# Routing split into single steps between VectorE's other work, with all engines' orders laid out anew

### What is the reference?

```python
x = x + self_attention(layernorm(x))          # 16 heads, heads by plain reshape (N, 16, L, 16), softmax over axis 2
x = x + cross_attention(layernorm(x), ctx)    # 16 heads, mask |i - j| <= 64, softmax over keys
h = layernorm(x).reshape(-1, 256)
probs = softmax(h @ router_w.T)               # 8 experts
topk_vals, topk_idx = top_k(probs, 2)
topk_w = topk_vals / (topk_vals.sum(-1) + 1e-6)
out = sum over the two of (expert_out[topk_idx] + probs[topk_idx]) * topk_w   # expert_out = h @ expert_weights
x = x + out
```

### Which lines change?

VectorE's `route()` falls apart into the calls `route_total` to `route_done`, one for each dependent step (the assignments of `stepped(n)` are those of the old chain); the waits for `base_ready` and `second_scaled`, which stood before the first step, now stand before the last but one. `statistics` no longer aggregates; `aggregate` is a call of its own. The lists of calls of all engines and the table of banks are in a new order. The arithmetic is the same. The small moves on SyncE (the load of the context goes behind the relayout of K1), GpSimd (`deviation3` first, `clear_operands` behind `residual2`) and in the second half of ScalarE's list are left out here.

```diff
 BANK_USERS = [
-    ("f0", EXPERTS, 4), ("turn_ctx", CROSS, 1), ("f1", EXPERTS, 3), ("f2", EXPERTS, 6), ("f3", EXPERTS, 2),
-    ("s0", SELF, 5), ("s1", SELF, 0), ("f4", EXPERTS, 3), ("f5", EXPERTS, 1), ("turn_h2", CROSS, 4),
-    ("f6", EXPERTS, 2), ("f7", EXPERTS, 4), ("o2", ROUTE, 6), ("k2", CROSS, 3), ("s2", SELF, 4),
-    ("q2", CROSS, 2), ("s3", SELF, 5), ("s4", SELF, 3), ("s5", SELF, 1), ("v2", CROSS, 0),
-    ("turn_h3", ROUTE, 4), ("s6", SELF, 6), ("turn_h1", PROJECT, 5), ("logits", ROUTE, 2), ("s7", SELF, 4),
-    ("k1", PROJECT, 0), ("q1", PROJECT, 6), ("c0", CROSS, 3), ("c1", CROSS, 5), ("c2", CROSS, 4),
-    ("t0", CROSS, 1), ("c3", CROSS, 0), ("c4", CROSS, 2), ("t1", CROSS, 3), ("v1", PROJECT, 1),
-    ("t2", CROSS, 5), ("c5", CROSS, 4), ("attended", CROSS, 6), ("c6", CROSS, 0), ("t3", CROSS, 3),
-    ("turn_o1", SELF, 2), ("t4", CROSS, 5), ("c7", CROSS, 1), ("t5", CROSS, 3), ("o1", SELF, 4),
-    ("t6", CROSS, 2), ("t7", CROSS, 1), ("turn_r", CROSS, 2),
+    ("f0", EXPERTS, 4), ("f1", EXPERTS, 5), ("turn_ctx", CROSS, 6), ("s0", SELF, 3), ("f2", EXPERTS, 1),
+    ("s1", SELF, 2), ("f3", EXPERTS, 0), ("turn_h2", CROSS, 5), ("s2", SELF, 4), ("k2", CROSS, 6),
+    ("o2", ROUTE, 3), ("f4", EXPERTS, 2), ("s3", SELF, 1), ("q2", CROSS, 3), ("f5", EXPERTS, 5),
+    ("s4", SELF, 2), ("s5", SELF, 3), ("f6", EXPERTS, 0), ("v2", CROSS, 4), ("turn_h3", ROUTE, 1),
+    ("f7", EXPERTS, 6), ("turn_h1", PROJECT, 0), ("s6", SELF, 4), ("s7", SELF, 5), ("logits", ROUTE, 3),
+    ("k1", PROJECT, 6), ("c0", CROSS, 1), ("c1", CROSS, 2), ("q1", PROJECT, 0), ("c2", CROSS, 4),
+    ("t0", CROSS, 1), ("c3", CROSS, 3), ("c4", CROSS, 5), ("t1", CROSS, 6), ("v1", PROJECT, 2),
+    ("c5", CROSS, 0), ("attended", CROSS, 1), ("t2", CROSS, 4), ("c6", CROSS, 3), ("turn_o1", SELF, 6),
+    ("t3", CROSS, 2), ("c7", CROSS, 5), ("t4", CROSS, 4), ("o1", SELF, 6), ("t5", CROSS, 4), ("t6", CROSS, 2),
+    ("t7", CROSS, 3), ("turn_r", CROSS, 6),
 ]
...
@@ -736,24 +736,24 @@
 
 
                 high_ctx()
+                scale_second(0)
                 high_o2()
-                scale_second(0)
-                scale_second(1)
                 self_exps(0)
                 high_h2()
-                scale_second(2)
-                scale_second(3)
                 self_exps(1)
                 high_k2()
+                scale_second(1)
                 self_exps(2)
                 high_q2()
+                scale_second(2)
                 self_exps(3)
+                self_exps(4)
+                self_exps(5)
                 high_h3()
-                self_exps(4)
                 high_h1()
-                self_exps(5)
+                scale_second(3)
+                self_exps(6)
                 router_exps()
-                self_exps(6)
                 self_exps(7)
                 high_k1()
                 high_q1()
...
 
-            def statistics(k, g, source, ready):
+            def statistics(k, source, ready):
                 for b in range(PAIR):
                     last = nc.vector.bn_stats(stats[k][:, b, :], source[:, b, :])
                 last.then_inc(ready, 1)
+
+            def aggregate(k, g, ready):
                 wait_alone(dve, ready, g + 1)
                 for b in range(PAIR):
                     last = nc.vector.bn_aggr(moments[k][:, b, :], stats[k][:, b, :])
@@ -904,13 +906,10 @@
                             in1=y[:, 0, :], op0=ALU.mult, op1=ALU.add).then_inc(first_summed, 1)
 
                 STEPS = 18
-                done = [0]
-
-                def step(ins):
-
-                    done[0] += 1
-                    ins.then_inc(r_step, 1)
-                    dve.wait_ge(r_step, STEPS * gr + done[0])
+
+                def stepped(n):
+
+                    dve.wait_ge(r_step, STEPS * gr + n)
...
-                def route():
-
-                    if not active(i, ROUTE):
-                        return
-                    dve.wait_ge(r_exped, gr + 1)
-                    wait(dve, base_ready, gr)
-                    wait(dve, second_scaled, EX * gr)
...
-                    assert done[0] == STEPS, done
-                    nc.vector.tensor_copy(r_key[:, :, 0:1], r_c[:, :, 0:1]).then_inc(routed, 1)
+                def route_total():
+
+                    if active(i, ROUTE):
+                        dve.wait_ge(r_exped, gr + 1)
+                        nc.vector.reciprocal(r_rsum[:], r_sum[:]).then_inc(r_step, 1)
+
+                def route_share():
+
+                    if active(i, ROUTE):
+                        stepped(1)
+                        nc.vector.tensor_tensor(r_p[:], r_exp[:], wide(r_rsum[:], EX), ALU.mult).then_inc(r_step, 1)
+
+                def route_top(j):
+
+                    if active(i, ROUTE):
+                        stepped(2 + 6 * j)
+                        nc.vector.tensor_reduce(r_top[:, :, j], (r_p, r_rest)[j][:], AX.X, ALU.max).then_inc(r_step, 1)
+
...
+                def route_spread():
+
+                    if active(i, ROUTE):
+                        stepped(16)
+                        nc.vector.tensor_tensor(r_wh[0][:], r_hot[0][:], wide(r_w[:, :, 0], EX), ALU.mult)
+                        nc.vector.tensor_tensor(r_wh[1][:], r_hot[1][:], wide(r_w[:, :, 1], EX), ALU.mult)
+                        nc.vector.tensor_tensor(r_pw[:], r_top[:], r_w[:], ALU.mult).then_inc(r_step, 1)
+
+                def route_sum():
+
+                    if active(i, ROUTE):
+                        stepped(17)
+                        wait(dve, base_ready, gr)
+                        wait(dve, second_scaled, EX * gr)
+                        nc.vector.tensor_reduce(r_bias[:], r_pw[:], AX.X, ALU.add)
+                        nc.vector.tensor_tensor(r_c[:], r_wh[0][:], r_wh[1][:], ALU.add).then_inc(r_step, 1)
+
+                def route_done():
+
+                    if active(i, ROUTE):
+                        stepped(18)
+                        nc.vector.tensor_copy(r_key[:, :, 0:1], r_c[:, :, 0:1]).then_inc(routed, 1)
...
 
 
                 sum_first(0)
-                low_o2()
                 self_max(0)
                 low_ctx()
                 self_max(1)
+                low_o2()
                 statistics1()
                 low_h2()
                 sum_first(1)
+                self_max(2)
+                self_invert(0)
+                add_x2()
+                aggregate1()
+                statistics_x2()
+                aggregate_x2()
                 sum_first(2)
-                sum_first(3)
-                add_x2()
-                self_invert(0)
-                self_max(2)
+                low_k2()
                 self_invert(1)
-                low_k2()
-                normalize3()
                 self_max(3)
-                self_max(4)
                 low_q2()
                 self_invert(2)
+                self_max(4)
+                normalize3()
+                self_max(5)
+                sum_first(3)
                 normalize1()
                 split_first()
-                self_max(5)
-                low_h3()
                 self_invert(3)
-                self_max(6)
                 add_v2()
                 self_invert(4)
+                low_h3()
+                self_max(6)
                 low_h1()
+                self_invert(5)
+                self_max(7)
                 router_max()
-                self_max(7)
-                self_invert(5)
-                route()
+                route_total()
                 cross_max(0)
                 self_invert(6)
+                route_share()
                 self_invert(7)
+                route_top(0)
                 cross_max(1)
+                low_k1()
                 copy_w_row()
-                low_k1()
                 cross_max(2)
+                route_equal(0)
+                low_q1()
                 cross_max(3)
                 cross_max(4)
-                low_q1()
+                route_key(0)
                 copy_turned(1)
                 cross_max(5)
+                add_v1()
                 cross_max(6)
-                add_v1()
                 copy_turned(3)
                 low_o1()
+                route_place(0)
+                route_hot(0)
                 cross_max(7)
+                route_rest()
+                route_top(1)
+                route_equal(1)
                 copy_turned(5)
+                add_x1()
+                statistics_x1()
+                invert_r()
+                aggregate_x1()
+                route_key(1)
+                route_place(1)
+                copy_turned(7)
+                route_hot(1)
+                route_norm()
+                route_invert()
+                route_weights()
                 split_later()
                 lay_k1()
-                invert_r()
-                copy_turned(7)
-                add_x1()
+                route_spread()
+                route_sum()
+                route_done()
                 divide_o2()
                 normalize2()
...
 
```

(142 more changed lines are left out.)

### What did one profiled run look like?

How to read it: one execution, slowest core, us unless ns; L and a number is a source line. 1 busy time by engine, 2 the same in 40 slices (tenths; PEclk the granted TensorE clock), 3 DMA queues, 4 the chain that set the end, 5 groups by cost and what they waited for, 6 DMA issues and landing times.

```text
span 831.7 us, 21096 instructions
## 1 busy us (share of the span) xinstructions
PE 715.3 (86%) x5954; PEld 587.8 (71%) x5954; DVE 666.6 (80%) x2519; ACT 603.3 (73%) x2610; POOL 210.8 (25%) x296
## 2 busy tenths in 40 slices
PE   0367888989898998989898999989898999988677
PEld 0346676868677786868787777878687777767456
DVE  7757788897978888897979788897979788776643
ACT  2465878696969788796969778786969788783632
POOL 7001112314131232314131232314131232214032
PEclk9778999999999999999999999999999999989598
DMA  7514332231423332231423333231413333201100
GB/s 190 163 35 137 87 103 78 78 110 39 113 73 89 101 88 79 84 103 40 112 63 89 101 88 91 81 95 47 112 56 89 101 88 90 72 19 46 45 13 13
DMA packets 79337, 68.68 MB, mean 83 GB/s; under 512 B 12984, under 2 KB 79296, under 8 KB 79296
## 3 DMA queue, kind: packets, MB, share of 16 engines
q1 hardware_dynamic: 79296, 68.20, 29.4%
HBM read 13.38 MB, written 4.19 MB: 21 GB/s over the span
## 4 chain that ended last, share of the span: by engine, by line
PE 58%; DVE 19%; ACT 12%; issue 7%; POOL 2%; SPq 1%; DMA 1%; DVEq 0%; POOLq 0%; ACTq 0%
PE bank L1324 21%; ACT space L589 10%; PE bank L1198 9%; PE bank L1271 6%; PE bank L1186 5%; PE bank L1287 4%; PE bank L1176 4%; PE bank L1227 3%; PE bank L1259 3%; DVE bank L880 2%; DVE nmax L827 2%; DVE h L821 1%; PE small L1245 1%; DVE q_split L803 1%; DVE space L889 1%
## 5 line engine op out<-in xcount | busy, mean ns | idle before, releaser
L589 ACT ACTIVATE space<-bank,nmax 128x128 f32<-128x128 f32 x1024 | 367.6, 416 | 41.9 <-DVE nmax L880 23.8
L589 ACT ACTIVATION_READ_ACCUMULATOR space<-bank,nmax 128x1 f32 x1024 | 258.7, 255 | 0.0
L1324 PE MATMUL bank<-w_experts,turned_h 128*128 128x512 f32 x768 | 199.0, 403 | 0.0
L1324 PEld LDWEIGHTS bank<-w_experts,turned_h 128*128 128x128 f32 x768 | 140.2, 191 | 27.8
L880 DVE CUSTOM_DVE_ANT_0 bank<-bank,mask 128x128 f32<-128x128 f32 x512 | 131.8, 324 | 13.3 <-PE bank L1259 12.2
L661 ACT ACTIVATE space<-bank,r_c 128x256 f32<-128x256 f32 x128 | 55.1, 472 | 85.8 <-PE bank L1324 71.4
L515 POOL TENSOR_TENSOR space<-space 128x256 f32<-128x256 f32 x128 | 95.0, 742 | 75.9 <-ACT space L661 61.4
L1271 PE MATMUL bank<-ident,space 128*128 128x128 f32 x512 | 86.9, 302 | 14.6 <-ACT space L589 14.6
L827 DVE TENSOR_REDUCE nmax<-bank 128x4 f32<-128x512 f32 x128 | 85.5, 679 | 10.9 <-PE bank L1227 10.9
L536 POOL TENSOR_TENSOR o<-v,w_tok 128x512 f32<-128x512 f32 x16 | 17.0, 1060 | 288.6 <-DMA w_tok<-w_row 288.6
L1271 PEld LDWEIGHTS bank<-ident,space 128*128 128x128 f32 x512 | 60.7, 151 | 32.0 <-ACT space L589 21.9
(11 more groups left out here) (116 smaller groups left out, 1214.2 us busy)
## 6 DMA issues: line engine op xcount, KB each, us to landing
qs<-q_split SPq DMA_DIRECT2D x192, 128.0 KB, 2.4
ks_in<-k_split SPq DMA_DIRECT2D x96, 128.0 KB, 2.4
ks<-k_split SPq DMA_DIRECT2D x96, 128.0 KB, 2.4
x_in<-in_x SPq DMA_DIRECT2D x16, 256.0 KB, 2.7
c_in<-in_ctx SPq DMA_DIRECT2D x16, 256.0 KB, 3.0
out<-space SPq DMA_DIRECT2D x16, 256.0 KB, 2.2
space<-in_L_ffn_expert_weights SPq DMA_DIRECT2D x3, 512.0 KB, 7.2
w_tok<-w_row SPq DMA_DIRECT2D x64, 4.0 KB
```

Source lines behind the costliest of these rows:

```text
L589: last = nc.scalar.activation(e[:, u % SLOTS, hh, b, :], scores[:, col:col + P], ACT.Exp, bias=nmax[:, u, hh * PAIR + b:hh * PAIR + b + 1] ...
L1324: last = nc.tensor.matmul(bank[:, bank_of(f"f{f}"), :], turned_h3[:, xp, c, b * TOK:(b + 1) * TOK], WE[:, wp, c, col:col + 2 * D], start=( ...
```

### What were the times without the change?

| what | value |
|---|---|
| median of three runs | 834.68 us |
| the profiled execution, its span | 833.52 us, 831.7 us |
| busy over the span: PE (TensorE), DVE (VectorE), ACT (ScalarE), POOL (GpSimd) | 715.3, 666.6, 603.3, 210.8 us |
| 350 to 575 us: PE busy in five stretches of 45 us | 41.52 to 42.18 us each (one from 395 us: 42.18) |
| 350 to 395 and 395 to 440 us: granted TensorE clock | 1.00 and 0.96 of full |
| 710 to 755, 755 to 800, 800 to 831 us: PE busy | 39.70, 35.33, 21.52 us |
| the same three: granted TensorE clock | 0.92, 0.81, 0.83 |
| chain that ended last, by engine | PE 58%, DVE 19%, ACT 12%, issue 7% |

### What was predicted before the run?

The prediction took TensorE to pace the steady part: 1.3 us net from waits plus 0.2 from the clock, over eleven iterations 16.5 us, plus 2 us in partly filled ones, 834.7 - 18.5 = 816 us, range 800 to 833.

### What happened to the run time?

Run time went down by 3.9%.

The changed kernel takes 801.96 us (median of four runs, 800.09 to 804.16) against 834.23 us before (four runs), a ratio of 0.9614 with a 95% interval of 0.9586 to 0.9643: 32.3 us faster. The profiled execution spans 798.3 us, 33.4 us less than the 831.7 us before.

A forecast was written before the change was run, and what follows sets the result against it.

The forecast's parts named there:

- TensorE paces the steady part: Between 350 and 575 us TensorE is busy about 41.9 of each 45 us and idles about 3.2 us a period.
- the wait for reciprocals behind the routing block: Self attention's weight sums wait for VectorE's reciprocals, 1.9 us a period; the change was to take 1.5 off.
- Laid between other work, a step costs VectorE half: Routing steps on VectorE: about half of 0.2 us each, giving VectorE about 2 us a period back.
- 0.4 us a period off the waits for exponentials: TensorE's waits for ScalarE's exponentials, 0.7 us a period before, were to shrink by 0.4.
- the sum of 1.3 us by named waits: Net per period: 1.5 off reciprocals and 0.4 off exponentials, with 0.6 given back to new waits.
- 0.2 us a period from the clock: The clock falls to 0.96 in about every second stretch; fewer pauses were to give 0.2 us a period back.
- Eleven full periods at 1.5 us, 16.5 us: Gain of the full iterations: 1.5 us a period over eleven of them, 16.5 us.
- Only 2 us at the ends: Partly filled iterations: routing steps nearly alone, TensorE waits on chains that stay as long; only 2 us gained.
- The strongest way to slower: Late routing before ScalarE's base, or self attention's scores behind K1's relayout, costs TensorE 2 us a period beyond the gain: 845 us.

### Why was the prediction right on the direction and half of the size?

**The main cause.** The change gains 32.3 us, in two places. About 23 us come from the iterations up to the fourteenth group's routing, whose period fell from 46.58 to 44.73 us, and need two things at once. With the routing alone split, in the old order, the kernel took 846.2 us at a period of 47.6 us, 12 us more than before; with all new orders and the routing in one block, 837.0 us at 47.1 us, 3 us more than before; with both, 802.0 us at 44.73 us. About 16 us come from the last two iterations with routing, and about 6 us are lost again at the start. Half of the 16 us is the residual, norm and turn ahead of the last router, which now run behind expert products; undone, that costs 8.1 us (810.0 us). The other half, 8.7 us, lies in the two cross attention stretches, where TensorE no longer waits 2.68 and 3.40 us for the relayout of Q2 and the mean granted clock rose from 0.84 to 0.90 and from 0.61 to 0.74; this was read from the traces and not tested by a run.

**TensorE paces the steady part, and the wait for reciprocals behind the routing block is the one to take away: right.** It was 9.2 us in five stretches of 45 us and has left TensorE's waits. Putting the block back into the changed kernel made it 2.26 us at each pass and the period 47.1 us.

**Laid between other work, a step costs VectorE half, so VectorE gets about 2 us a period back, and that shortens the period: wrong as a mechanism.** Counted from each routing instruction's start to the start of VectorE's next instruction, the 22 of them took 4.2 us in the block and 4.5 us in the changed kernel. Some did cost 0.1 instead of 0.2 us, but many still stand behind one another, and one took 1.2 us. VectorE's busy time rose by 0.5 us a period. What the change took away is waiting: VectorE idles 2.2 us less a period, and the reciprocals and the first maxima no longer stand behind a block.

**The split was reckoned as if it worked by itself: incomplete.** In the old order TensorE did the first cross attention scores behind two projections, and VectorE had nothing else to do for 3.4 of the 4.2 us of the block. The split moved the steps out of nearly free time into a full stretch. In the new order the early scores matter: with the first two put back behind the projections, the changed kernel took 821.6 us and its period rose by 1.35 us. But early scores alone do not help the old order (845.8 us), where Q2 was projected so late that the score waited 0.68 us for its relayout. Moving VectorE's residual sum forward as well made it worse (855.1 us).

**0.4 us a period off the waits for exponentials: wrong in sign.** They rose from 3.4 to 9.1 us in 225 us. With the 3.4 us of waits for copies, nearly all that the reciprocals gave up came back as new waits. Still, a period is shorter at equal clock by 1.69 us, 1.01 us in busy time as the profile models it (42.93 to 41.92 us) and 0.68 in idle time (3.49 to 2.81 us). So the sum of 1.3 us by named waits was near the measured 1.69 us partly by luck. What shortened the modelled busy time of the same work is not settled.

**0.2 us a period from the clock: right.** Before, a period with a mean granted clock of 1.00 took 46.42 us and the mean was 46.58, so 0.16 us; after, every stretch of 45 us from 125 to 710 us shows 1.00.

**Eleven full periods at 1.5 us, 16.5 us: near.** Measured are 1.85 us, or 20.4 us over eleven.

**Only 2 us at the ends, since chains there stay as long: this term was mis-sized.** The end gave 16.5 us (14.7 between the last three routings, 1.8 behind them) and the start took 5.8 us, so the ends gave 10.7 us, with 1.4 more in the iteration ahead of them. The chains do stay about as long, but what counted was what TensorE did meanwhile. In the last iteration with routing it had, before, done all expert products by then: from 804.6 to 811.1 us it did only one turn, and the router's twelve matmuls took 2.72 us after it, where they take 1.50 us now. Now it has 21 expert products to do while the norm is worked out. The diff shows this: the output projection moved from behind the fifteenth half to behind the seventh, with the same list in every iteration. The projection of Q2 moved forward likewise: in the iteration ahead it runs 11.1 instead of 7.6 us before the router's maximum, and its relayout, issued from 740.3 to 744.0 us, has landed when TensorE comes to the scores at 747.75 us.

**The strongest way to slower, a late finish of the routing: seen, but without visible harm in the new order.** ScalarE waits 2.7 us at each pass for the last routing step before it makes the base of the output, and none of TensorE's waits in the steady part is on the base or on the self attention work right behind it. In the old order the late finish costs 2.3 us on ScalarE at that point; whether this is what kept the split from paying there was not isolated.

**Left open.** The clearing of the Q2 waits at the end was not tested by itself. Which further moves the split needs beside early scores and an earlier Q2 is not known: the new bank table ties them together, and they could not be taken one by one. The 5.8 us lost at the start belong to the new orders and not to the split: the first routing came at 126 to 128 us in the three runs made from the changed kernel and at 121 to 124 us in those made from the old one. Their cause was not tested.

### What carries over to other kernels?

Before you split a block of small dependent steps on one engine, look at what the engine would wait for next if the block were gone, and move that first: the split paid here only with other work ready at that moment. That alone was not enough, though; in the old order with early scores it still lost 11 us. Where all engines follow fixed lists, one part of a re-laid order can lose what the whole gains (here 12 us lost against 32 us gained), so a test of one part does not price it in the whole. In the last iterations of a software pipeline, keep independent products behind the start of the long chain and not ahead of it: one such place was worth 8 us. The same holds for a projection whose result must still be laid out anew by a transfer: start it while other products are left to do. That is read from the traces; no run tested it.

### What did the hardware show beyond that?

A routing step on VectorE with two 128x16 inputs in SBUF took 0.18 us in the block and once per period 1.14 us in the changed kernel. Timeline of VectorE, then of GpSimd:

```profile
458.08 1.14 DVE L951 TENSOR_TENSOR r_key<-r_eq,falling 128x16 f32<-128x16 f32 x1
...
457.91 1.27 POOL L472 TENSOR_TENSOR x_o<-x_in,brow 128x512 f32<-128x512 f32 x1 [6.40 <-DVE stats L810]
```

It ends when GpSimd's addition ends, at about 459.2 us. The Trainium skill, SBUF — State Buffer, section "SBUF: two separate sides", says that a GpSimd operation and a VectorE operation with two SBUF inputs exclude each other on a shared port pair for a whole instruction, if GpSimd's reads SBUF too, as this addition does; the trace agrees with it in this place. So a step of 0.2 us can cost 1 us merely by where it is laid. In the block before, no GpSimd instruction ran between 400 and 406 us.
